# Row maxima of an attention kernel from two bf16 parts, two heads at a time as row tiles of 64, last in each step

## The chip, the cores and the metric

The kernel runs on one core of one Trainium2 chip. The metric is device microseconds for one execution of the whole program, the median of the timed runs. The engines are named as in the profile: PE is TensorE (PEld its weight loads), ACT is ScalarE, DVE is VectorE, POOL is GpSimd and SP is SyncE, which issues most of the DMAs.

## What is computed

The input x is 8 batches of 1024 tokens by 256 features. Two layers follow one another; each normalises x and adds two branches to it, a causal attention with 16 heads of 16 features, and a mixture of eight experts of which each token uses two. Layer 0 has two matrices per expert with a relu between, layer 1 has one. Cut to what matters here:

```python
xn = _layernorm(x)
x = x + attention0(xn) + experts0(xn)     # (8, 1024, 256)
xn = _layernorm(x)
x = x + attention1(xn) + experts1(xn)
# attention: scores = Q K^T / sqrt(16), causal; p = exp(scores - m) with m the largest
# score of the row; result = (p V / sum p) Wo^T. 16 heads of 16 features.
```

The subtracted m only keeps the exponentials in range: it cancels in the quotient.

## The kernel before, in words

The work is 16 runs (`NR`), one per batch and layer; two batches alternate. All runs lie on one list of steps. A run has 48 steps (`NU`), and its preparation reaches up to 45 steps ahead of them, so that it is mixed into the steps of the run before. In every step each engine issues its part of several stages in a fixed order, written out in the five functions `step(g)`; `at_step` and tables like `PROJ`, `VALUES`, `XT`, `Y`, `TURN` say which stage has work in which step.

**Attention.** Heads are taken in four groups of four (`NG`, `GH`), queries in two halves of 512 columns (`CH`): 8 sets per run. A unit is one set with one tile of 128 keys; 16 units belong to the first half and 32 to the second, of 512 to 128 query columns, so 48 units, one per step. For one unit and each of the four heads j, PE multiplies keys by queries (`scores`, L1147) into a bank of PSUM, ACT takes the exponential into `probs` (`exponentials`, L722), POOL cuts the diagonal (`causal`, L621), and one step later PE multiplies by the values (`attend`, L1210): the four heads as four column tiles of 32, in fp32, which is two instructions per head, eight in all.

**Three bf16 parts.** Q and K are split after the projection (L1290) into three bf16 parts, stored to DRAM (`store_parts`, L454) and loaded back by `load_stack` (L464) as stacks of 96 rows: the six products of parts that count, 16 rows each. Two more rows (`SROWS` is 98) hold ones in the keys and the negated row maximum, in two parts, in the queries, so that `scores` gives the score less the maximum.

**Row maxima.** They are found ahead of time, with queries as rows: `maxima` (L1160) multiplies the 96 rows for one head, one tile of 128 queries and up to 512 keys into a bank `pmx`, and DVE takes the largest (`maximum`: L875 for whole blocks, L879 with the causal mask for those on the diagonal). There are 192 such pieces per run, four in every step (`PER_STEP`), beginning 12 steps before the run's first unit (`MAX0`). When a set is complete, at step `TURN`, DVE negates and splits the maxima (`split_maxima`, L1042, L1043), PE transposes them (`turn_maxima`, L1222), DVE copies them to `mT` (L1049), and SP writes them into the stack of queries (`load_maxima`, L492).

**Banks.** PSUM has eight banks: four in a ring `pmx` (maxima, projection, sets, transposed maxima, output projection; DVE reads most of them), three in a ring `pst` (scores, transposed tokens, expert results, values, transposed x; ACT reads them), and `po`. The k-th use of a ring waits until the use three (or four) places before it has been read. `uses()` counts the uses in the order in which PE makes them.

**The order in a step of PE** was: tokens of an expert tile transposed (`turn_tokens`, L1168, every second step), then for each head j its piece of the maxima and its scores; `hidden` (L1179, layer 0) after the scores of head 0; ahead of the scores of head 2 the work of `XT`, `PROJ`, `VALUES` and `Y`; ahead of those of head 3 `expert_out` (L1194); then sets and maxima turned (L1228, L1222), `attend` of the unit before, and rare work. In short, with M for a piece of the maxima and S for scores:

```
tokens, M0 S0 hidden, M1 S1, M2 (XT PROJ VALUES Y) S2, M3 expert_out S3, set, turn, attend(g-1)
```

ACT reads in the same order. DVE took the four maxima with the other work between them (routing of the experts, `combine`, statistics, `split_projection`), then `attention_output` and `turn_maxima`.

Of the kernel before, what the change touches and what calls it, by code (L numbers as in the profile page):

```python
# [39 lines left out]
SROWS = STACK + MROWS  # L40
# [3 lines left out]
BLOCKS = ((0, 3), (0, 2), (0, 1)), ((0, 3), (1, 3), (2, 3))  # L44
# [22 lines left out]
def pieces_of(n):  # L67

    c = n // NG
    return [(j, t, a, min(a + BANK, (t + 1) * P)) for a in range(0, (c + 1) * BANK, BANK)  # L70
            for j in range(GH) for t in range(c * HT, (c + 1) * HT)]
# [5 lines left out]
TURN = [MAX0 + (max(i for i, (m, _) in enumerate(PIECES) if m == n) + 1) // PER_STEP for n in range(NSETS)]  # L77
# [19 lines left out]
GATE_PLACES = [0, 2, 3] + list(range(8, 21)) + list(range(24, 38))  # L97
# [84 lines left out]
def uses():  # L182

    mx, st = {}, {}
    for g in range(BEGIN, NR * NU + END - NU):
        if tile_turned(g):
            st["tokens", *tile_turned(g)] = len(st)
        work = maxima_at(g)
        turns = at_step(g, TURN)
        for j in range(GH):  # L190
            for q, n, k in work[j:j + 1]:
                mx["max", q, n, k] = len(mx)
# [9 lines left out]
            if j == 3 and tile_out(g):  # L202
                st["out", *tile_out(g)] = len(st)
            if unit(g):
                st["unit", *unit(g), j] = len(st)
            if j == 0 and tile_hidden(g):
                st["hidden", *tile_hidden(g)] = len(st)
        for q, n in set_ended(g):
            mx["set", q, n] = len(mx)
        for n, q in turns:  # L210
            mx["turn", q, n] = len(mx)
# [6 lines left out]
        for _, q in at_step(g, [INVERSE]):  # L218
            mx["rows", q] = len(mx)
    return mx, st  # L220
# [5 lines left out]
def attention_moe_kernel(nc, A, out):  # L226
    ctx = ExitStack()
    with ctx:
# [95 lines left out]
        qk_dram = nc.dram_tensor("qk_parts", (2, CH, NG, 2, 3, DH * GH, BANK), BF16, kind="Internal").ap()  # L324
# [59 lines left out]
        k_ones = sem("k_ones")  # L384
        dve_done = sem("dve_done")
# [46 lines left out]
        def _(sp):  # L432
# [16 lines left out]
            def store_parts(q, c, tile):  # L449
                for m in range(2):  # L450
                    sp.wait_ge(parts_ready, parts_no(q, c, 2 * tile + m) + 1)
                    for half_tile in range(2):
                        rows = slice(half_tile * DH * GH, (half_tile + 1) * DH * GH)
                        sp.dma_start(qk_dram[q % 2, c, 2 * tile + half_tile, m].rearrange("a p t -> p a t"),  # L454
                                     parts[rows, tile, m]).then_inc(qk_stored[tile], 16)

            def load_stack(q, n, m, buf, s):
                c, g = n // NG, n % NG
                sp.wait_ge(qk_stored[g // 2], (q * CH + c + 1) * 64)
                src = qk_dram[q % 2, c, g, m].rearrange("a (d h) t -> (a d) (h t)", h=GH)  # L460
                row = 0
                for a, b in BLOCKS[m]:
                    rows = (b - a) * DH
                    sp.dma_start(buf[row:row + rows].rearrange("p h t -> p (h t)"),  # L464
                                 src[a * DH:b * DH]).then_inc(s, 16)
                    row += rows
# [21 lines left out]
            def load_maxima(q, n):  # L488
                sp.wait_ge(mx_read, mx_done("turn", q, n))
                for a in range(MROWS):  # L490
                    row = qs[STACK + a:STACK + a + 1, set_no(q, n) % QRING].rearrange("p h (n q) -> p (h n) q", q=P)
                    sp.dma_start(row, mT[a * GH * HT:(a + 1) * GH * HT, :]).then_inc(mrow_loaded, 16)  # L492
# [75 lines left out]
        def _(pool):  # L568
# [114 lines left out]
            for g in PROGRAM:  # L683
                step(g)
                if g == DEVIATIONS[1]:
                    pool.wait_ge(rstd_ready, CH)
                    link(pool.memset(k_second[STACK:P].bitcast(F32), TWO_ONES))
                    pool.sem_inc(k_ones, 1)

        @block.scalar  # L690
        def _(act):
# [65 lines left out]
            def high_parts(q, c, n):  # L757
                need(act, qk_stored[n // 2], (q * CH + c) * 64)
# [28 lines left out]
            def step(g):  # L787
# [8 lines left out]
                if unit(g):  # L796
                    exponentials(*unit(g), 1)
# [8 lines left out]
                if unit(g):  # L806
                    exponentials(*unit(g), 2)
                if tile_out(g):
                    take_result(*tile_out(g))
                if unit(g):  # L810
                    exponentials(*unit(g), 3)
# [23 lines left out]
        def _(dve):  # L835
# [203 lines left out]
            def split_maxima(q, n):  # L1039
                dve.wait_ge(mx_read, mx_done("max", q, n, len(pieces_of(n)) - 1))  # L1040
                m = GH * HT
                link(dve.tensor_scalar(mparts[:, 0:m], rmax[:, n % 2], -1.0, None, ALU.mult))  # L1042
                dve.scalar_tensor_tensor(out=mparts[:, m:2 * m], in0=rmax[:, n % 2], scalar=-1.0, in1=mparts[:, 0:m],  # L1043
# [21 lines left out]
            def step(g):  # L1065
                work = maxima_at(g)
                for n, q in at_step(g, TURN):
                    split_maxima(q, n)
                for m in range(4):
                    for piece in work[m:m + 1]:  # L1070
                        maximum(*piece)
                    if m == 1:
                        for c in range(CH):
                            for a, q in at_step(g, STATS[c]):
                                statistics(q, c, a)
                            for a, q in at_step(g, NORMALISE[c]):
                                normalise(q, c, a)
                        for a, q in at_step(g, COMBINE):
                            combine(q, a)
                    if m == 3:  # L1080
                        for part, q in at_step(g - 1, FIND):
                            find_slots(q, part)
                    for part, place_at in enumerate(GATE_PLACES):
                        for q in [run_at(g, GATES + place_at // 4)]:
                            if q is not None and place_at % 4 == m:
                                gates(q, part)
                    if m == 2:
                        for (c, n), q in at_step(g, PROJ):
                            split_projection(q, c, n)
                        for b, q in at_step(g, Y):  # L1090
                            add_attention(q, b)
# [6 lines left out]
                for _, q in at_step(g, [INVERSE]):  # L1098
                    take_rows(q)

# [16 lines left out]
            dve.memset(k_first[STACK:P].bitcast(F32), TWO_ONES).then_inc(k_ones, 1)  # L1117
# [8 lines left out]
        def _(pe):  # L1126
# [10 lines left out]
            def scores(q, u, j):  # L1137
# [3 lines left out]
                if (q, u, j) == (0, 0, 0):  # L1141
                    pe.wait_ge(k_ones, 2)
                if j == 0 and k == 0:
# [3 lines left out]
                pe.matmul(ps[:, 0:w], keys[0:SROWS, j, k % HT * P:(k % HT + 1) * P],  # L1147
                          qs[0:SROWS, set_no(q, n) % QRING, j, a:a + w], start=True, stop=True).then_inc(st_full, 1)

            def maxima(q, n, k):  # L1150
                j, t, a, b = pieces_of(n)[k]
                if k == 0:
                    pe.wait_ge(q_loaded[set_no(q, n) % QRING], (set_no(q, n) // QRING + 1) * 48)
                    if n < NG:
                        pe.wait_ge(k_first_loaded[n], (q + 1) * 48)
                if k == GH * HT:
                    pe.wait_ge(k_second_loaded[second_no(q, n) % KRING], (second_no(q, n) // KRING + 1) * 48)
# [153 lines left out]
            def step(g):  # L1311
                work = maxima_at(g)
# [81 lines left out]
```

## Time and profile before

| | |
|---|---|
| median of 3 runs | 3087.09 us (3080.8 to 3089.62) |
| span of the profiled execution, first to last instruction | 3081.5 us |
| granted clock of TensorE, mean | 0.993 |
| PE busy | 2982.1 us (97%) |
| DVE busy | 2421.1 us (79%) |
| ACT busy | 1972.9 us (64%) |
| POOL busy | 1191.8 us (39%) |

The profiled execution has no time listed apart from the three; its span lies 5.6 us under their median, and 0.7 us over the fastest. Busy time of PE runs from a matmul's first column to the modelled end of its last, and matmuls overlap; so 97% does not say how densely columns follow one another. For that one reads the distance between the starts of two matmuls.

### The profile page before, as it was taken

Reading aid. Unit: us, or ns where it says so; the run is one execution under the profiler, and the core shown is the slowest. Engines: PE = TensorE matmul, PEld = TensorE weight load, DVE = VectorE, ACT = ScalarE, POOL = GpSimd, SP = SyncE. Lnnn points to the kernel's source line nnn. Section 1 sums busy time; section 2 is a strip of 40 time slices with the busy share of each in tenths; the row PEclk is TensorE's granted clock in tenths of the full one; section 3 lists DMA queues with packets and bytes.
Section 4 is the critical chain, followed back from the end, with each engine's and each line's share of the span. In section 5 each row is a group of like instructions: output and inputs, shape, how many; then the busy total and the mean of one; then the engine's idle time right before and its main releaser. Section 6 shows DMA issues by size and latency. Waiting matters only on the chain.

```text
span 3081.5 us, 62739 instructions
## 1 busy us (share of the span) xinstructions
PE 2982.1 (97%) x19312; PEld 1582.3 (51%) x19312; DVE 2421.1 (79%) x7517; ACT 1972.9 (64%) x4954; POOL 1191.8 (39%) x1424
## 2 busy tenths in 40 slices
PE   6999999999999999999999999999999999999998
PEld 3555545444565554545455555454545556544443
DVE  7777788887777878888777887878888777787884
ACT  2666666666666666666666666666666666666665
POOL 3325234252523525335252342534435243252533
PEclk8999999999999999999999999999999999999999
DMA  5766455363655645446374554635547465453642
GB/s 166 208 180 198 133 152 156 109 191 115 187 170 145 178 136 162 132 123 186 110 211 140 166 165 134 176 110 152 178 117 212 138 176 161 126 164 109 170 137 66
DMA packets 276876, 473.27 MB, mean 154 GB/s; under 512 B 52960, under 2 KB 185792, under 8 KB 274496
## 3 DMA queue, kind: packets, MB, share of 16 engines
q1 hardware_dynamic: 236928, 379.48, 40.9%
q0 software_dynamic: 29952, 81.83, 10.2%
q10 hardware_dynamic: 9664, 7.93, 0.9%
q8 instruction: 159, 2.61, 0.4%
q14 instruction: 173, 1.42, 0.2%
HBM read 344.19 MB, written 130.03 MB: 154 GB/s over the span
## 4 chain that ended last, share of the span: by engine, by line
PE 81%; DVE 10%; issue 4%; ACT 3%; POOL 1%; DMA 0%; ACTq 0%; DVEq 0%; POOLq 0%
PE po L1210 17%; PE pmx L1160 15%; PE pst L1147 13%; PE pst L1194 10%; PE pmx L1290 6%; PE pst L1179 5%; DVE pmx L879 4%; PE pst L1301 4%; PE pmx L1249 3%; PE pst L1168 3%; PE pmx L1228 2%; PE pst L1216 2%; DVE rmax L875 1%; ACT probs L722 1%; ACT oraw L751 1%
## 5 line engine op out<-in xcount | busy, mean ns | idle before, releaser
L722 ACT ACTIVATE probs<-pst 128x512 f32<-128x512 f32 (+3 forms) x3072 | 1401.8, 497 | 413.5 <-PE pst L1147 409.7
L621 POOL TENSOR_SCALAR_AFFINE_SELECT probs<-probs 128x512 f32<-128x512 f32 x512 | 326.7, 638 | 1464.7 <-ACT probs L722 1463.6
L875 DVE TENSOR_REDUCE rmax<-pmx 128x1 f32<-128x512 f32 x1024 | 671.1, 683 | 127.6 <-PE pmx L1160 121.0
L1147 PE MATMUL pst<-qs,k_first 98*128 98x512 bf16 (+3 forms) x2048 | 688.6, 342 | 8.7 <-ACT probs L722 4.3
L1160 PE MATMUL pmx<-k_first,qs 96*128 96x512 bf16 (+2 forms) x2048 | 668.0, 343 | 16.1 <-DVE rmax L879 5.0
L879 DVE CUSTOM_DVE_ANT_0 pmx<-pmx,mask,rmax 128x128 f32<-128x128 f32 (+3 forms) x1024 | 534.5, 555 | 162.7 <-PE pmx L1160 152.9
L1210 PE MATMUL po<-probs,v 128*32 128x512 f32 (+3 forms) x6144 | 657.5, 500 | 4.2 <-POOL probs L621 4.1
L879 DVE CUSTOM_DVE_ANT_0 pmx<-pmx,mask 128x128 f32<-128x128 f32 (+3 forms) x1024 | 483.4, 510 | 125.7 <-PE pmx L1160 124.5
L594 POOL DMA_INDIRECT xg<-xn_rows,rows_of x368 | 357.9, 973 | 95.7 <-issue 51.4
L1160 PEld LDWEIGHTS pmx<-k_first,qs 96*128 96x128 bf16 x2048 | 198.6, 98 | 348.0 <-issue 122.5
L1160 PE MATMUL pmx<-k_second,qs 96*128 96x128 bf16 (+3 forms) x1024 | 304.2, 301 | 17.5 <-DVE otok L1016 8.7
L1147 PE MATMUL pst<-qs,k_second 98*128 98x512 bf16 (+3 forms) x1024 | 300.3, 301 | 3.0 <-ACT probs L722 2.2
L608 POOL DMA_INDIRECT yk<-y_slots,slot x256 | 244.9, 957 | 123.2 <-DVE x L1036 46.3
L1147 PEld LDWEIGHTS pst<-qs,k_first 98*128 98x128 bf16 x2048 | 199.5, 98 | 178.0 <-ACT probs L722 50.7
L879 DVE DVE_READ_ACCUMULATOR2_ANT rmax<- 128x1 f32 x2048 | 288.5, 141 | 0.0
L744 ACT ACTIVATE ys<-pst 128x256 f32<-128x256 f32 x368 | 142.8, 388 | 181.1 <-PE pst L1194 137.4
L1290 PE MATMUL pmx<-xnT,wqk 128*128 128x512 f32 x512 | 247.6, 607 | 7.3 <-DVE rmax L875 6.5
L1210 PEld LDWEIGHTS po<-probs,v 128*32 128x32 f32 x6144 | 121.1, 108 | 219.9 <-issue 171.2
L727 ACT ACTIVATE xgT<-pst 128x256 f32<-128x256 f32 x368 | 142.6, 387 | 119.7 <-PE pst L1168 117.2
L627 POOL TENSOR_TENSOR parts<-rest,parts 128x512 bf16<-128x512 f32 x128 | 148.8, 1163 | 178.1 <-ACT parts L766 178.1
L761 ACT ACTIVATE parts<-pmx 128x512 bf16<-128x512 f32 x128 | 76.4, 597 | 191.8 <-PE pmx L1290 191.8
L1194 PE MATMUL pst<-wt,hT 128*128 128x256 f32 x736 | 194.7, 386 | 3.2 <-ACT probs L722 3.2
(143 smaller groups left out, 3626.4 us busy)
## 6 DMA issues: line engine op xcount, KB each, us to landing
wt<-w_tiles SPq DMA_DIRECT2D x161, 513.0 KB
qk_parts<-parts SPq DMA_DIRECT2D x256, 192.0 KB
y_slots<-ys SPq DMA_DIRECT2D x368, 128.0 KB
wt<-w_tiles SPq DMA_DIRECT2D x184, 256.0 KB
qs<-qk_parts SPq DMA_DIRECT2D x128, 192.0 KB
xn_rows<-xn SPq DMA_DIRECT2D x16, 1024.0 KB, 6.4
qs<-qk_parts SPq DMA_DIRECT2D x128, 128.0 KB
k_first<-qk_parts SPq DMA_DIRECT2D x64, 192.0 KB, 3.8
```

Of the source, the lines that this page charges most:

```text
L594: pool.indirect_dma_start(out=xg[:, m % XRING], out_offset=None, in_=xn_dram[q % 2], in_offset=bass.IndirectOffsetOnAxis(ap=rows_of[:, q % ...
L608: pool.indirect_dma_start(out=yk[:, m % GRING], out_offset=None, in_=y_dram[q % 2], in_offset=bass.IndirectOffsetOnAxis(ap=slot[:, q % 2, ...
L621: pool.affine_select(out=tri, in_=tri, compare_op=ALU.is_ge, fill=0.0, base=0, pattern=[[0, GH], [1, P]], channel_multiplier=-1).then_inc( ...
L722: act.activation(probs[:, u % 2, j, 0:w], ps[:, 0:w], ACT.Exp, scale=DH ** -0.5).then_inc(st_read, 1)
L875: dve.tensor_reduce(rmax0[:, col:col + 1], src, AX_X, ALU.max).then_inc(mx_read, 1)
L879: dve.tensor_tensor_reduce(out=src, in0=src, in1=mask[:, BANK - (b - a):BANK], op0=ALU.add, op1=ALU.max, scale=1.0, scalar=rmax0[:, col:co ...
L1147: pe.matmul(ps[:, 0:w], keys[0:SROWS, j, k % HT * P:(k % HT + 1) * P], qs[0:SROWS, set_no(q, n) % QRING, j, a:a + w], start=True, stop=Tru ...
L1160: pe.matmul(bk[:, 0:b - a], qs[0:STACK, set_no(q, n) % QRING, j, t % HT * P:(t % HT + 1) * P], keys[0:STACK, j, 0:b - a], start=True, stop ...
L1179: mm = pe.matmul(ps[:, j * P:(j + 1) * P], wt[:, m % WRING, a:a + P], xgT[:, m % 2, k], start=(k == 0), stop=(k == KD - 1))
L1194: mm = pe.matmul(ps[:, 0:D], src[:, m % 2, k], wt[:, m % WRING, a:a + D], start=(k == 0), stop=(k == KD - 1))
L1210: mm = pe.matmul(po[HS * j:HS * (j + 1), BANK - w:BANK], v[:, q % 2, k, col:col + HS], probs[:, u % 2, j, 0:w], start=(k == 0), stop=(u in ...
L1290: mm = pe.matmul(ps[:], wqk[l][:, m, k, tile * P:(tile + 1) * P], xnT[:, k, c * BANK:(c + 1) * BANK], start=(k == 0), stop=(k == KD - 1))
```

## The change

Four things change together.

1. **The maxima use two of the three parts.** The products of the upper two parts of Q with the upper two of K are four of the six blocks, 64 rows (`MAIN`). `maxima` now multiplies these 64 rows alone. `scores` still uses all six blocks.
2. **Two heads stand beside each other.** Heads 0 and 1 of a group (side 0) have the 64 rows at partitions 0 to 63, the other 32 rows (`REST`) at 64 to 95 and the rows of the maximum at 96 and 97. Heads 2 and 3 (side 1) are mirrored: rows of the maximum at 0 and 1, zeros to 31, the 32 rows at 32 to 63, the 64 rows at 64 to 127; their scores multiply 128 rows in place of 98. The pieces are ordered so that two that follow one another are the same tile of a head of side 0 and of one of side 1; and a step on the diagonal has tiles 0 and 3, or 1 and 2.
3. **The maxima stand last in each step**, on PE behind `attend`, and on DVE behind everything else. `attend` is moved behind the turned sets, the output's transposes and the rare work. XT, PROJ, VALUES and Y are moved behind the scores of head 0, on PE and ACT. Scores 1, 2 and 3 follow one another, with only `expert_out` before the last. `TURN` is one step later.
4. **Loads and stores.** A stack is loaded by six DMAs of 32 rows (16 outer rows, two parts each) in place of three of 48, 32 and 16 rows; a part of a tile is stored by one DMA in place of two. The two DMAs of the maxima write two rows of two heads each, in place of one row of four heads.

```
tokens, S0 hidden (XT PROJ VALUES Y), S1, S2, expert_out S3, set, turn, attend(g-1), M0 M1 M2 M3
```

```diff
+MAIN, REST = 4 * DH, 2 * DH
+SIDES = (0, 1), (2, 3)
+MAIN_AT, REST_AT, MAX_AT = (0, P - MAIN), (MAIN, P - MAIN - REST), (STACK, 0)
+SCORE_ROWS = (STACK + MROWS, P)
...
-            for j in range(GH) for t in range(c * HT, (c + 1) * HT)]
+    return [(side[i], c * HT + t, a, min(a + BANK, (c * HT + t + 1) * P)) for a in range(0, (c + 1) * BANK, BANK)
+            for i in range(len(SIDES[0])) for two in ((0, 3), (1, 2)) for t in two for side in SIDES]
...
-TURN = [MAX0 + (max(i for i, (m, _) in enumerate(PIECES) if m == n) + 1) // PER_STEP for n in range(NSETS)]
+TURN = [MAX0 + 1 + (max(i for i, (m, _) in enumerate(PIECES) if m == n) + 1) // PER_STEP for n in range(NSETS)]
...
 load_stack
-                for a, b in BLOCKS[m]:
-                    rows = (b - a) * DH
-                    sp.dma_start(buf[row:row + rows].rearrange("p h t -> p (h t)"),
-                                 src[a * DH:b * DH]).then_inc(s, 16)
+                for side, heads in enumerate(SIDES):
+                    dst = buf[:, heads[0]:heads[-1] + 1].rearrange("p h t -> p (h t)")
+                    for half in range(2):
+                        row = MAIN_AT[side] + half * 2 * DH
+                        two = (src[side, :, 0:2] if m == 0 else
+                               src[side, :, 1 + half].unsqueeze(1).broadcast_to([DH, 2, len(heads) * BANK]))
+                        sp.dma_start(dst[row:row + 2 * DH], two).then_inc(s, 16)
+                    sp.dma_start(dst[REST_AT[side]:REST_AT[side] + REST], src[side, :, 0:3:2]).then_inc(s, 16)
...
 maxima (PE)
-                pe.matmul(bk[:, 0:b - a], qs[0:STACK, set_no(q, n) % QRING, j, t % HT * P:(t % HT + 1) * P],
-                          keys[0:STACK, j, 0:b - a], start=True, stop=True).then_inc(mx_full, 1)
+                main = slice(MAIN_AT[j // len(SIDES[0])], MAIN_AT[j // len(SIDES[0])] + MAIN)
+                pe.matmul(bk[:, 0:b - a], qs[main, set_no(q, n) % QRING, j, t % HT * P:(t % HT + 1) * P],
+                          keys[main, j, 0:b - a], start=True, stop=True).then_inc(mx_full, 1)
...
 step (PE)
                 for j in range(GH):
-                    for piece in work[j:j + 1]:
-                        maxima(*piece)
-                    if j == 2:
+                    if j == 3 and tile_out(g):
+                        expert_out(*tile_out(g))
+                    if unit(g):
+                        scores(*unit(g), j)
+                    if j == 0:
+                        if tile_hidden(g):
+                            hidden(*tile_hidden(g))
                         for (c, k), q in at_step(g, XT):
                             turn_x(q, c, k)
...
-                if unit(g - 1):
-                    attend(*unit(g - 1))
...
+                if unit(g - 1):
+                    attend(*unit(g - 1))
+                for piece in maxima_at(g):
+                    maxima(*piece)
```

At the start DVE and POOL set a few more rows to zero and to ones (`qs`, `k_first`, `k_second`) than before.

## Rows read from the trace of the kernel before

**Rows 1.** the page: its head, busy time of PE, and the chain that ended last

```profile
span 3081.5 us, 62739 instructions
...
PE 2982.1 (97%) x19312; PEld 1582.3 (51%) x19312; DVE 2421.1 (79%) x7517; ACT 1972.9 (64%) x4954; POOL 1191.8 (39%) x1424
...
PE 81%; DVE 10%; issue 4%; ACT 3%; POOL 1%; DMA 0%; ACTq 0%; DVEq 0%; POOLq 0%
```

**Rows 2.** timeline of PE from 1740 us: start us, us, engine line op, tiles

```profile
1741.29 0.38 PE L1147 MATMUL pst<-qs,k_first 98*128 98x512 bf16 x1
1741.60 1.06 PE L1210 MATMUL po<-probs,v 128*32 128x512 f32 x8
1742.60 0.23 PE L1160 MATMUL pmx<-k_first,qs 96*128 96x128 bf16 x1
1742.66 0.38 PE L1147 MATMUL pst<-qs,k_second 98*128 98x512 bf16 x1
...
1744.49 0.38 PE L1160 MATMUL pmx<-k_first,qs 96*128 96x512 bf16 x1
1744.71 0.39 PE L1147 MATMUL pst<-qs,k_second 98*128 98x512 bf16 x1
...
1749.98 1.88 PE L1290 MATMUL pmx<-xnT,wqk 128*128 128x512 f32 x4
1751.69 0.27 PE L1147 MATMUL pst<-qs,k_second 98*128 98x256 bf16 x1
```

**Rows 3.** PE groups by form: busy us, mean ns of one, idle before

```profile
L1160 PE MATMUL pmx<-k_first,qs 96*128 96x512 bf16 x1280 | 468.6, 381 | 6.1 <-DVE rmax L879 3.3 <-DVE otok L1016 2.6
...
L1160 PE MATMUL pmx<-k_second,qs 96*128 96x512 bf16 x256 | 97.5, 381 | 10.0 <-DVE otok L1016 8.7 <-DVE rmax L879 1.0
```

**Rows 4.** timeline of the last steps, in which no maxima are left

```profile
3051.51 0.82 PE L1147 MATMUL pst<-qs,k_first 98*128 98x512 bf16 x3
3052.00 2.07 ACT L722 ACTIVATE probs<-pst 128x512 f32<-128x512 f32 x4 [0.39 <-PE pst L1147]
...
3052.65 0.39 PE L1147 MATMUL pst<-qs,k_first 98*128 98x512 bf16 x1 [0.32 <-ACT probs L722]
...
3052.97 1.07 PE L1210 MATMUL po<-probs,v 128*32 128x512 f32 x8
...
3060.49 0.34 PE L1147 MATMUL pst<-qs,k_second 98*128 98x128 bf16 x3
...
3061.14 0.23 PE L1147 MATMUL pst<-qs,k_second 98*128 98x128 bf16 x1 [0.32 <-ACT probs L722]
```

**Rows 5.** ACT groups by form

```profile
L722 ACT ACTIVATE probs<-pst 128x512 f32<-128x512 f32 x1536 | 864.0, 606 | 180.5 <-PE pst L1147 180.4
...
L727 ACT ACTIVATE xgT<-pst 128x256 f32<-128x256 f32 x368 | 142.6, 387 | 119.7 <-PE pst L1168 117.2
...
L735 ACT ACTIVATE hT<-pst,wt 128x128 f32<-128x128 f32 x368 | 115.0, 363 | 69.3 <-PE pst L1179 68.8 <-PE pst L1147 0.6
...
L751 ACT ACTIVATE oraw<-po 128x512 f32<-128x512 f32 x128 | 78.3, 612 | 4.4 <-PE po L1210 4.4
```

**Rows 6.** DVE groups by form

```profile
L875 DVE TENSOR_REDUCE rmax<-pmx 128x1 f32<-128x512 f32 x1024 | 671.1, 683 | 127.6 <-PE pmx L1160 121.0
...
L1042 DVE TENSOR_SCALAR mparts<-rmax 128x16 bf16<-128x16 f32 x128 | 44.9, 351 | 3.8
...
L1043 DVE SCALAR_TENSOR_TENSOR mparts<-rmax,mparts 128x16 bf16<-128x16 f32 x128 | 42.9, 335 | 4.4
```

**Rows 7.** who PE waited for: us in total, times, longest us

```profile
PE pmx L1160 <- DVE rmax L879: 13.0, 32, 0.8
...
PE pmx L1160 <- DVE otok L1016: 11.4, 23, 0.7
```

**Rows 8.** busy time of each engine in one stretch: us, busy us (x instructions)

```profile
1500.00:1700.00 200.00, 195.61 (x1287) 106.08 (x1285) 154.78 (x481) 130.69 (x331) 74.72 (x88) 0.99 0.55 163
```

**Rows 9.** timeline of SP's queue: a stack loaded by three DMAs

```profile
1501.81 1.31 SPq L464 DMA_DIRECT2D k_second<-qk_parts  x3
```

More of the change, by code:

```diff
@@ L96 @@
 GATES = -26
-GATE_PLACES = [0, 2, 3] + list(range(8, 21)) + list(range(24, 38))
+GATE_PLACES = [0, 2, 3] + list(range(8, 20)) + [19] + list(range(24, 38))
 GATE_ROWS = GATES + 5
@@ L187, in uses @@
             st["tokens", *tile_turned(g)] = len(st)
-        work = maxima_at(g)
-        turns = at_step(g, TURN)
         for j in range(GH):
-            for q, n, k in work[j:j + 1]:
-                mx["max", q, n, k] = len(mx)
-            if j == 2:
+            if j == 3 and tile_out(g):
+                st["out", *tile_out(g)] = len(st)
+            if unit(g):
+                st["unit", *unit(g), j] = len(st)
+            if j == 0:
+                if tile_hidden(g):
+                    st["hidden", *tile_hidden(g)] = len(st)
                 for (c, k), q in at_step(g, XT):
@@ L201, in uses @@
                     mx["y", q, b] = len(mx)
[L202 to L207, printed above, removed]
         for q, n in set_ended(g):
             mx["set", q, n] = len(mx)
-        for n, q in turns:
+        for n, q in at_step(g, TURN):
             mx["turn", q, n] = len(mx)
@@ L219, in uses @@
             mx["rows", q] = len(mx)
+        for q, n, k in maxima_at(g):
+            mx["max", q, n, k] = len(mx)
     return mx, st
@@ L805, in step @@
                     take_values(q, t)
[L806 to L811, printed above, removed]
+                for j in range(1, GH):
+                    if j == 3 and tile_out(g):
+                        take_result(*tile_out(g))
+                    if unit(g):
+                        exponentials(*unit(g), j)
                 for _, q in at_step(g, [GATES + 1]):
@@ L1065, in step @@
             def step(g):
-                work = maxima_at(g)
                 for n, q in at_step(g, TURN):
                     split_maxima(q, n)
[L1069 to L1091, printed above, removed]
+                for c in range(CH):
+                    for a, q in at_step(g, STATS[c]):
+                        statistics(q, c, a)
+                    for a, q in at_step(g, NORMALISE[c]):
+                        normalise(q, c, a)
+                for a, q in at_step(g, COMBINE):
+                    combine(q, a)
+                for part, q in at_step(g - 1, FIND):
+                    find_slots(q, part)
+                for part, place_at in enumerate(GATE_PLACES):
+                    for q in [run_at(g, GATES + place_at // 4)]:
+                        if q is not None:
+                            gates(q, part)
+                for (c, n), q in at_step(g, PROJ):
+                    split_projection(q, c, n)
+                for b, q in at_step(g, Y):
+                    add_attention(q, b)
                 for q, n in set_ended(g):
@@ L1311, in step @@
             def step(g):
-                work = maxima_at(g)
                 if tile_turned(g):
@@ L1326, in step @@
                             project_output(q, b)
-                    if j == 3 and tile_out(g):
-                        expert_out(*tile_out(g))
-                    if unit(g):
-                        scores(*unit(g), j)
-                    if j == 0 and tile_hidden(g):
-                        hidden(*tile_hidden(g))
                 for q, n in set_ended(g):
```

71 lines of the change are left out of this document (40 added, 31 removed).

## The prediction

> **What bounds the kernel now.** I read the page's head first, then the chain, then the distances between the starts of matmuls, then the waits. PE is busy 97% of the span, and 81% of the chain that ended last is PE [rows 1]. Busy time alone doesn't prove that PE is full, since ends overlap; the starts do. A matmul of 512 bf16 columns is followed 0.22 us later by the next (1744.49 to 1744.71), one of 128 columns after 0.06 us [rows 2], so columns stream at 0.43 ns each without a gap. The waits that the profile gives PE are small: its two largest on DVE within the steady part are 13.0 and 11.4 us in all [rows 7]. DVE has room, 155 of 200 us in a typical stretch, and ACT more, 131 of 200 [rows 8]. So PE's instruction stream sets the pace, and what the change takes from it or adds to it counts fully, waits included.
>
> **The maxima, halved.** There are 192 pieces in each of 16 runs, 3072 in all. Half of them have 512 columns (1280 and 256) [rows 3]; the others have 384, 256 or 128, 512 of each by the tiling of the diagonal; the mean is (1536 x 512 + 512 x (384 + 256 + 128)) / 3072 = 384 columns. That is 3072 x 384 / 512 x 0.22 = 507 us of PE. The trace shows no row tiles; its nearest rows are the column tiles of `attend`: eight fp32 matmuls of 512 columns in 1.00 us (1741.60 to 1742.60) [rows 2], where one takes 1.71 / 4 = 0.43 us (1749.98 to 1751.69) [rows 2], so four run beside one another and the group costs little more than two. I take pairs as fully side by side: -253 us. Bounds: 0 if they run one after another, -253.
>
> The Trainium skill ("TensorE: Matmul & The Clock Gate", on packing small matmuls) gives 3.07 times the speed for four row tiles. An estimate by that page, 0.77 of the ideal, would make pairs 1.53 times as fast, a saving of 176 us and a sum 77 us higher than mine; no row here shows row tiles, and the column tiles come nearer to the ideal.
>
> **One more change of the array's shape per step.** Before `attend` the distance from a 512-column score is 0.31 us (1741.29 to 1741.60) where 0.22 is usual; behind it 1.00 us go where two passes take 0.86 [rows 2]. So entering or leaving the tiled shape costs 0.09 to 0.14 us. Before there were two such changes per step (into `attend`, out of it); now there are three (into it, into row tiles, out of them). 768 steps x 0.09 = +69 us; bounds 0 and 108.
>
> **Scores that follow one another.** This is the largest cost. The scores' ring has three banks, so score 3 waits until ACT has read score 0. Before, three pieces of maxima lay between scores 0 and 3 and covered that. In the last steps of the program no maxima are left, and the new order can be seen there: scores 0 to 2 start at 3051.51, score 3 at 3052.65, 1.14 us later, with the wait put down to ACT; 3 x 0.22 = 0.66 is streaming, 0.48 us is wait. With 128 columns it is 0.65 us (3060.49 to 3061.14), of which 0.18 streams: again 0.47 [rows 4]. It is one chain: 0.49 us from score 0's start to ACT's (3051.51 to 3052.00) [rows 4], then 606 ns of exponential [rows 5]. What of this is covered elsewhere? In steps with PROJ (8 of 48) or Y (4) PE multiplies for 1.7 us or more behind score 0 into the other ring: no wait. In the other 36 there is none or a stage whose own bank takes a place in the ring of three. Tokens (387 ns to read) come ahead of scores 0 and 1, and hold up score 2; `hidden` (two relus of 363 ns) [rows 5], transposed x and the values hold up score 3; `expert_out` waits itself for score 0. Worked out with the same latencies each gives 0.4 to 0.55 us. So 36 x 16 = 576 steps x 0.48 = +276 us; bounds 0.35 and 0.6 each, 200 and 345.
>
> In layer 0 `expert_out` falls into the odd steps, where ACT often has a set (612 ns) [rows 5] or the middle part of a projection between exponentials 0 and 1. Score 3 waits for exponential 1 there. About 16 steps in each of 8 runs x 0.3 us = +38 us; bounds 0 and 60.
>
> **The transposed maxima wait for DVE.** DVE now gets its four pieces at once at the end of a step, and needs up to 4 x 0.683 = 2.7 us for them, then 0.351 + 0.335 us for the split [rows 6]: some 3.4 us into PE's next step. PE reaches `turn_maxima` after tokens, four scores and their wait, 1.7 us in layer 1, and 0.86 later in layer 0; nothing passes it, not even `attend`, which is now behind it. Y or the values cover three of the eight such steps of a run. For the other five I take 1.2 us (layer 1) and 0.4 us (layer 0), on average 0.5 over all 128: +64 us; bounds 0 and 130. Before, DVE took the maxima as they came, and `attend` was still behind.
>
> **What comes back.** The waits on DVE of rows 7 came from maxima taken one by one; with a slower step they go: -24 us; bounds 0 and -90, since some hide under modelled ends.
>
> **Edits at nothing.** Scores of side 1 with 128 rows in place of 98 stream the same columns. Six DMAs per stack cost SP twice as much, 1.31 us for three [rows 9], so 16 stacks take 42 us of SP's queue in a run of 190; stores, weights and maxima queued behind them come 1.3 us later, with two steps or more to spare. If that cover goes, PE waits for `mrow_loaded`, up to 1.3 us in 128 steps. The zeroed rows cost DVE a few us at the start. DVE's arithmetic is the same.
>
> **Sum**, on the span: 3081.5 - 253 + 69 + 276 + 38 + 64 - 24 = 3251.5, and the 5.6 us by which the median lies over it: **3257 us**, 5.5% slower. The gain on PE is real but ACT's latency, which the maxima used to cover, comes out into the open.
>
> **Rivals.**
> *Faster: the experts' work covers the scores' gap.* Place: between scores 0 and 3 in the 36 steps. If tokens, `hidden` and `expert_out` covered it as the maxima did, the 276 and 38 would go, and the sum is 2943 us. It decides below (253 - 69 - 64 + 24) / 576 = 0.25 us per step, all extras in layer 0 left out; the rows show 0.48. For it: 46 of 48 steps have such work. Against it: each such result takes a place in the same ring and ACT's time. Chance 0.09.
> *DVE becomes the bound.* Combining, routing and maxima meet in a third of the steps, and DVE is at 155 of 200 before [rows 8]. If it ends last in 16 steps of each run by 0.4 us more, that is 102 us: 3359 us. Against it: the step gets longer, so its share falls to about 74% (2421 of 3257). The Trainium skill ("TensorEngine Tiling (Array Packing)", on the PSUM bottleneck) says that tiling speeds up TensorE but not the emptying of PSUM, which may become the limit. Chance 0.13.
> *The row tiles don't run side by side*, so the change doesn't do what it says: +253, 3510 us. Against it: the column tiles do. Chance 0.04.
> *No difference*, by waits of half the size and twice the recovered time: 0.04.
>
> **How the numbers follow.** My forecast has the remaining 0.70. What a measurement can tell from no change is 0.3%, 9 us. Faster 0.09 is the first rival, same 0.04, slower 0.87 the rest. The range takes the bounds of the terms not all at one end: 3130 (less wait at scores and turns, more recovered) to 3370 (with the DVE rival and pairs at less than twice). It leaves out the faster rival, the serial tiles and small tails.
>
> **What the profile after would show.** Two maxima of side 0 and 1 start within some 0.06 us, and the four of a step take half the former distance. Scores 0 to 3 of a plain step have 1.14 us from first to last, with PE's wait on L722 at some 0.48 us, hundreds of times. The transposed maxima wait for DVE's split, about 1 us in layer 1. PE's busy share falls by several points and DVE's to about 75%. The forecast is wrong if the gap before score 3 is under 0.25 us on average, if the maxima don't shorten, or if PE waits most for DVE's maxima or for loads.

## The result, and the profile after

The changed kernel takes 3332.87 us (3327.84 to 3338.35, 4 runs); the kernel before, run beside it, 3085.03 us. The ratio is 1.0803, with a 95% interval of 1.0784 to 1.0822: 8% slower, 248 us. I had forecast 3257 us (+170 us against 3087) and a range of 3130 to 3370.

The page of the changed kernel: head, busy time, the main DMA queue, and the chain that ended last.

```profile
span 3329.4 us, 63266 instructions
...
PE 3002.3 (90%) x19312; PEld 1423.6 (43%) x19312; DVE 2366.8 (71%) x7520; ACT 1950.8 (59%) x4954; POOL 1190.8 (36%) x1426
...
q1 hardware_dynamic: 268160, 379.51, 36.4%
...
PE 70%; ACT 13%; DVE 10%; issue 5%; POOL 1%; DMA 0%; SPq 0%; ACTq 0%; DVEq 0%; POOLq 0%
```

Against [rows 1], PE is 90% busy in place of 97%, and ACT holds 13% of the chain where it held 3%: PE now waits, and mostly for ACT. The main DMA queue carries 379.5 MB as before, and its 31,232 more packets took no more time (36.4% of 3329 us in place of 40.9% of 3081). DVE has lost little work (2366.8 us busy against 2421.1).

PE's timeline, one part of it; columns are start, length of the group (modelled end), line, tiles, and idle time before it with what ended it. L1167 are maxima (L1160 before), L1153 scores (L1147), L1217 `attend`, L1175 tokens, L1186 `hidden`, L1201 expert results.

```profile
1747.62 0.61 PE L1167 MATMUL pmx<-k_first,qs 64*128 64x512 bf16 x4
1748.16 0.44 PE L1175 MATMUL pst<-ident,xg 128*128 128x128 f32 x2
1748.43 0.28 PE L1153 MATMUL pst<-qs,k_first 98*128 98x128 bf16 x2
1749.07 0.23 PE L1153 MATMUL pst<-qs,k_first 128*128 128x128 bf16 x1 [0.36 <-ACT xgT L735]
1749.33 1.10 PE L1201 MATMUL pst<-wt,hT 128*128 128x256 f32 x4
1750.27 0.22 PE L1153 MATMUL pst<-qs,k_first 128*128 128x128 bf16 x1
...
1751.53 0.39 PE L1153 MATMUL pst<-qs,k_first 98*128 98x512 bf16 x1
1751.75 1.06 PE L1186 MATMUL pst<-xgT,wt 128*128 128x128 f32 x8
1752.65 0.60 PE L1153 MATMUL pst<-qs,k_first 98*128 98x512 bf16 x2
1753.59 0.39 PE L1153 MATMUL pst<-qs,k_first 128*128 128x512 bf16 x1 [0.34 <-ACT hT L743]
1753.91 0.43 PE L1217 MATMUL po<-probs,v 128*32 128x128 f32 x8
```

*The row tiles work.* The four maxima of 512 columns take from 1747.62 to 1748.16, 0.54 us: two times 0.22 us of columns, and 0.09 for the change of shape at their end. Before, each took 0.22 us [rows 2]. Over the trace the two of a pair start 3 ns apart (median of the starts). *The change of shape costs what [rows 2] said*, 0.09 us.

*The scores wait.* In the first step of this cut tokens are transposed, scores 0 and 1 start at 1748.43, and score 2 only at 1749.07: it needs the bank of the tokens, which ACT reads late (ACT xgT). In the next step, with `hidden`, scores 1 and 2 start at 1752.65, and score 3 at 1753.59 in place of 1753.09: it waits for `hT`. The plain steps at the end of the program are as in [rows 4]:

```profile
3299.35 0.82 PE L1153 MATMUL pst<-qs,k_first 98*128 98x512 bf16 x3
3299.84 2.07 ACT L730 ACTIVATE probs<-pst 128x512 f32<-128x512 f32 x4 [0.39 <-PE pst L1153]
...
3300.49 0.39 PE L1153 MATMUL pst<-qs,k_first 128*128 128x512 bf16 x1 [0.32 <-ACT probs L730]
```

Again 1.14 us from score 0 to score 3 (3299.35 to 3300.49), of which 0.66 is streaming.

Who PE waited for, and busy time in the stretch of [rows 8]:

```profile
PE pst L1201 <- ACT probs L730: 44.8, 136, 0.4
PE pmx L1229 <- DVE mparts L1050: 31.4, 42, 1.5
PE pst L1153 <- ACT hT L743: 27.5, 78, 0.6
PE pst L1153 <- ACT xgT L735: 23.2, 64, 0.4
...
PE pst L1153 <- ACT probs L730: 15.0, 50, 0.7
PE pmx L1167 <- DVE otok L1021: 14.2, 15, 1.8
```

```profile
1500.00:1700.00 200.00, 179.85 (x1142) 80.10 (x1141) 149.34 (x471) 117.84 (x295) 74.18 (x88) 1.00 0.47 144
```

The waits of [rows 7] had been for DVE's maxima one by one, 13.0 and 11.4 us. Now expert results and scores wait for ACT, the transposed maxima (L1229) for DVE's split 31.4 us, and DVE's `attention_output` (otok) still holds up maxima, 14.2 us. Busy time of PE hides part of a wait behind modelled ends, so these rows show who, not how much.

How much comes from the starts. I took in each trace the time from every matmul's start to the next one's and added it up by what the first of the two is; each row adds up to the whole of PE's stream, waits and changes of shape included:

| us, start to next start | before | order_only | same_side | after |
|---|---|---|---|---|
| scores | 620 | 950 | 932 | 987 |
| maxima | 585 | 545 | 609 | 416 |
| tokens and expert results | 431 | 446 | 466 | 465 |
| `attend` | 608 | 608 | 609 | 610 |
| all else | 822 | 825 | 828 | 832 |
| first to last matmul | 3066 | 3374 | 3444 | 3310 |

The two in the middle are experiments. Maxima lost 169 us from before to after, and scores gained 367.

### The profile page after: what moved, and what is told of

It is laid out like the page before. It is cut to its first block, busy times and chain, and to the rows that moved or that the text cites. A ratio compares the mean times of both kernels' runs of the same rounds, so it can differ in the third digit from the quotient of the medians.

```text
span 3329.4 us, 63266 instructions
## 1 busy us (share of the span) xinstructions
PE 3002.3 (90%) x19312; PEld 1423.6 (43%) x19312; DVE 2366.8 (71%) x7520; ACT 1950.8 (59%) x4954; POOL 1190.8 (36%) x1426
## 3 DMA queue, kind: packets, MB, share of 16 engines
q1 hardware_dynamic: 268160, 379.51, 36.4%
## 4 chain that ended last, share of the span: by engine, by line
PE 70%; ACT 13%; DVE 10%; issue 5%; POOL 1%; DMA 0%; SPq 0%; ACTq 0%; DVEq 0%; POOLq 0%
PE po L1217 16%; PE pst L1201 10%; PE pmx L1167 10%; PE pst L1153 9%; PE pmx L1297 6%; PE pst L1186 5%; ACT probs L730 4%; PE pmx L1256 3%; PE pst L1175 3%; DVE rmax L880 3%; PE pst L1308 3%; DVE pmx L884 2%; ACT xgT L735 2%; PE pmx L1235 2%; ACT hT L743 2%
## 5 line engine op out<-in xcount | busy, mean ns | idle before, releaser
L730 ACT ACTIVATE probs<-pst 128x512 f32<-128x512 f32 (+3 forms) x3072 | 1361.0, 496 | 594.4 <-PE pst L1153 582.2
L880 DVE TENSOR_REDUCE rmax<-pmx 128x1 f32<-128x512 f32 x1024 | 634.7, 682 | 206.2 <-PE pmx L1167 205.4
L1153 PE MATMUL pst<-qs,k_first 128*128 128x512 bf16 (+7 forms) x2048 | 613.5, 344 | 79.8 <-ACT hT L743 19.6
L884 DVE CUSTOM_DVE_ANT_0 pmx<-pmx,mask,rmax 128x128 f32<-128x128 f32 (+3 forms) x1024 | 505.3, 555 | 243.9 <-PE pmx L1167 243.3
L1217 PE MATMUL po<-probs,v 128*32 128x512 f32 (+3 forms) x6144 | 658.7, 501 | 3.5 <-POOL probs L627 3.5
L1153 PEld LDWEIGHTS pst<-qs,k_first 98*128 98x128 bf16 (+1 forms) x2048 | 194.3, 97 | 398.8 <-issue 101.9
L1167 PE MATMUL pmx<-k_first,qs 64*128 64x512 bf16 (+3 forms) x2048 | 313.4, 345 | 12.7 <-DVE rest L1063 7.1
L1153 PE MATMUL pst<-qs,k_second 98*128 98x512 bf16 (+7 forms) x1024 | 251.2, 303 | 31.3 <-ACT xgT L735 10.9
L1201 PE MATMUL pst<-wt,xgT 128*128 128x256 f32 x736 | 201.1, 396 | 44.3 <-ACT probs L730 32.6
L1167 PEld LDWEIGHTS pmx<-k_first,qs 64*128 64x128 bf16 x2048 | 76.9, 94 | 372.8 <-issue 198.1
L1201 PE MATMUL pst<-wt,hT 128*128 128x256 f32 x736 | 201.7, 396 | 37.1 <-ACT probs L730 12.2
L1186 PE MATMUL pst<-xgT,wt 128*128 128x128 f32 x1472 | 195.8, 276 | 2.5 <-DMA wt<-in_b 2.5
L1217 PEld LDWEIGHTS po<-probs,v 128*32 128x32 f32 x6144 | 121.2, 108 | 173.1 <-issue 114.2
```

The lines of the kernel that those rows point to most:

```text
L730: act.activation(probs[:, u % 2, j, 0:w], ps[:, 0:w], ACT.Exp, scale=DH ** -0.5).then_inc(st_read, 1)
L880: dve.tensor_reduce(rmax0[:, col:col + 1], src, AX_X, ALU.max).then_inc(mx_read, 1)
L884: dve.tensor_tensor_reduce(out=src, in0=src, in1=mask[:, BANK - (b - a):BANK], op0=ALU.add, op1=ALU.max, scale=1.0, scalar=rmax0[:, col:co ...
L1153: pe.matmul(ps[:, 0:w], keys[0:rows, j, k % HT * P:(k % HT + 1) * P], qs[0:rows, set_no(q, n) % QRING, j, a:a + w], start=True, stop=True) ...
L1167: pe.matmul(bk[:, 0:b - a], qs[main, set_no(q, n) % QRING, j, t % HT * P:(t % HT + 1) * P], keys[main, j, 0:b - a], start=True, stop=True) ...
L1186: mm = pe.matmul(ps[:, j * P:(j + 1) * P], wt[:, m % WRING, a:a + P], xgT[:, m % 2, k], start=(k == 0), stop=(k == KD - 1))
```

## Experiments

They ran in three groups, each with the kernel before beside it (3085.5 us for experiments 1, 2, 4 and 5, 3081.1 us for 3 and 6 to 8, 3083.0 us for 9 and 10).

**1. The order alone (order_only).** The changed kernel's order of every step, with the stacks, loads, 96 rows and full array of before.

```diff
-                rows = SCORE_ROWS[j // len(SIDES[0])]
+                rows = SROWS
...
-                main = slice(MAIN_AT[j // len(SIDES[0])], MAIN_AT[j // len(SIDES[0])] + MAIN)
+                main = slice(0, STACK)
...
(load_stack, store_parts, load_maxima, split_maxima and the memsets as before)
```

> The new order alone: maxima last in each step on PE and DVE, the other stages behind score 0, but the 96-row stacks, the full array and the loads of the kernel before. Theory (the order costs; row tiles only give back): it lacks the saving of 253 us and the 69 us of one more change of shape, so 3333 + 253 - 69 = 3517 us, 432 us over the kernel before. Rival (the mirrored stacks, their many small loads or the row tiles cause the loss): near 3085 to 3150. PE's distance from score 0 to score 3 in a plain step of 512 columns is 1.14 us.

Measured: 3391.02 us (3388.17 to 3391.27), ratio 1.0993 (1.0975 to 1.1011). PE's timeline:

```profile
1753.68 0.72 PE L1158 MATMUL pmx<-k_first,qs 96*128 96x256 bf16 x4
1754.24 0.27 PE L1144 MATMUL pst<-qs,k_first 98*128 98x256 bf16 x1
...
1763.32 0.60 PE L1144 MATMUL pst<-qs,k_first 98*128 98x512 bf16 x2
1764.26 0.39 PE L1144 MATMUL pst<-qs,k_first 98*128 98x512 bf16 x1 [0.34 <-ACT hT L739]
1764.58 0.43 PE L1208 MATMUL po<-probs,v 128*32 128x128 f32 x8
```

The order alone costs 306 us, more than the whole change, so the loads and stacks of the change are not its cause; the rival falls. It is 126 us less than I expected, and since the expectation was the changed kernel plus 253 less 69, this points to pairs that give less than that. In the table scores have 330 us more than before and maxima 40 less. The step at 1763.32 shows where: 0.94 us from score 1 to score 3, which waits for ACT's relu, where two scores stream for 0.44. Four maxima, of 1280 columns together (a merged row names the first one's columns alone), take 0.56 us here (1753.68 to 1754.24) on the full array.

**2. No pairs (same_side).** The pieces are ordered so that the four of a step are all of one side. The four of a step then have 128, 512, 256 and 384 columns, or 512 each, where the changed kernel has pairs of one width. All else is the changed kernel.

```diff
-            for i in range(len(SIDES[0])) for two in ((0, 3), (1, 2)) for t in two for side in SIDES]
+            for side in SIDES for i in range(len(SIDES[0])) for two in ((0, 3), (1, 2)) for t in two]
```

> The changed kernel with its pieces in another order: the four maxima of a step are all of one side, so that no two matmuls that follow one another use different row tiles; everything else as in the changed kernel. Theory (pairs of opposite sides run fully beside one another and save 253 us): 3333 + 253 = about 3586 us; a little less, 3540, if waits take part of it up. Rival (the 64 rows alone, or PE's waits, make the pairing worth little): within 60 us of 3333. The four maxima of a step then start 0.22 us apart at 512 columns in place of two by two.

Measured: 3468.75 us (3465.45 to 3473.13), ratio 1.1253 (1.1234 to 1.1272). Four maxima of 128, 512, 256 and 384 columns, and what follows:

```profile
1748.95 0.76 PE L1167 MATMUL pmx<-k_first,qs 64*128 64x128 bf16 x4
1749.64 0.44 PE L1175 MATMUL pst<-ident,xg 128*128 128x128 f32 x2
```

They take 0.69 us, with the change of shape; 1280 columns at 0.43 ns are 0.55, +0.09. So they stand behind one another, but the kernel is only 136 us slower than the paired one: neither the 207 to 253 us of the theory nor the rival's 60 at most. The table splits that: maxima 193 us more, scores 55 us less. In the paired kernel PE comes to the end of its block sooner and finds a bank that DVE has not yet read: the fourth matmul starts 0.08, 0.13 and 0.09 us after the third on average (pieces of 512, of 128 and 512, and of 256 and 384 columns), where 0.003 is the median. That is some 77 us in 768 steps, and it lies where something else has just taken a place in the ring of four: 38 us in the 123 steps with a projection ahead of the block, 19 us in 49 with a set, but 5.5 us in the 389 steps with maxima alone. The 55 us behind scores stand ahead of other users of that ring: the projection starts 24 us later behind its score, the transposed maxima 17, the output projection 14.

From order_only to same_side, 78 us more, one changes the stacks, the loads, the 64 rows, the row tiles without pairs, and the order of the pieces: 768 x 0.092 = 71 us of shape changes, and 368 x 0.055 = 20 us at the tokens, whose first transpose takes 165 ns to the second's start behind a tiled shape and some 110 else, account for all of it; scores have 18 us less. Mirrored stacks and twice as many load DMAs cost nothing that shows.

**3. One more bank for the scores (ring34).** `MXRING, STRING = 3, 4` in place of 4, 3.

> The changed kernel with four banks in the ring of scores and three in the ring of maxima. It is for the distance between scores, not for the total. Theory (score 3 waits for the bank that ACT reads): in plain steps of 512 columns score 3 starts 0.66 us after score 0 in place of 1.14, and PE's waits for ACT fall by more than half. The fourth maximum then waits for DVE to have read the first, about 0.9 us in every step, so the whole gets slower: 3400 to 3800 us. Rival (the distance is ACT's pace or an issue cost and not the bank): the distance stays at 1.14.

One run: 3565.82 us. PE's timeline and its longest waits:

```profile
2004.98 0.39 PE L1153 MATMUL pst<-qs,k_first 98*128 98x512 bf16 x1
2005.21 1.06 PE L1186 MATMUL pst<-xgT,wt 128*128 128x128 f32 x8
2006.10 0.82 PE L1153 MATMUL pst<-qs,k_first 98*128 98x512 bf16 x3
2006.85 1.07 PE L1217 MATMUL po<-probs,v 128*32 128x512 f32 x8
2007.85 0.44 PE L1167 MATMUL pmx<-k_second,qs 64*128 64x128 bf16 x3
2008.59 0.39 PE L1167 MATMUL pmx<-k_second,qs 64*128 64x512 bf16 x1 [0.30 <-DVE rmax L884]
2008.90 0.44 PE L1175 MATMUL pst<-ident,xg 128*128 128x128 f32 x2
```

```profile
PE pmx L1167 <- DVE rmax L884: 165.5, 428, 0.9
PE pmx L1167 <- DVE rmax L880: 139.4, 249, 0.7
```

Score 0 at 2004.98, then `hidden`, then scores 1 to 3 from 2006.10, and `attend` at 2006.85: 0.75 us for three scores' 0.66 and the 0.09 of the change of shape. Score 3 waits for nothing, where the same step of the changed kernel has 0.5 us of wait (1752.65 to 1753.59). Start to next start, scores fall from 987 to 688 us, near the 620 of before, and the profile's waits of PE for ACT from 168 to 59 us in all. In the plain steps at the end of the program, where no maxima stand between, the same holds:

```profile
3532.39 1.04 PE L1153 MATMUL pst<-qs,k_first 98*128 98x512 bf16 x4
3533.36 1.06 PE L1217 MATMUL po<-probs,v 128*32 128x512 f32 x8
```

Four scores and the change of shape take 0.97 us, without a gap; score 3 starts 0.66 us after score 0 in place of 1.14. So the gap is the wait for the bank, and neither ACT's pace nor the cost of an issue. The price is as foretold: the fourth maximum waits for DVE (2007.85 to 2008.59), and maxima go from 416 to 986 us.

**4. Transposed maxima behind attend (turn_late).**

```diff
-                for n, q in at_step(g, TURN):
-                    turn_maxima(q, n)
...
                 if unit(g - 1):
                     attend(*unit(g - 1))
+                for n, q in at_step(g, TURN):
+                    turn_maxima(q, n)
```

> The changed kernel with the transposed maxima moved on PE from ahead of attend to behind it, nothing else. Theory (PE waits there for DVE's split, as much as the sum's 64 us or the 36 us that the starts show): 3333 - 36 to -64 = 3270 to 3300 us, and PE's wait for DVE mparts, 31 us in the profile, gone. Rival (DVE's lateness only moves on to the maxima behind): 3333 within 15 us, with the wait now at the maxima.

Measured: 3334.39 us (3333.17 to 3341.5), ratio 1.0820 (1.0802 to 1.0838): no difference. PE's wait for mparts is no longer among its nine longest, scores have 38 us less (949) and maxima 26 more (442), and the maxima's own wait for DVE's copy of the transposed ones (mT) rises from 2.8 to 10.5 us. The rival was right: the wait is DVE's lateness, and it moves on.

**5. The maxima between scores 1 and 2 (mid_two).** On PE the block of four moves there, on DVE ahead of `attention_output`.

```diff
 step (PE)
+                    if j == 2:
+                        for piece in maxima_at(g):
+                            maxima(*piece)
...
-                for piece in maxima_at(g):
-                    maxima(*piece)
```

> The changed kernel with the block of four maxima moved on PE from the end of the step to between scores 1 and 2, and on DVE ahead of the sets and the transposed maxima. Theory (the loss is ACT's latency laid open, and any work between the scores covers it): the waits of scores 2 and 3 and of the expert results go (about 336 us), the transposed maxima no longer wait (50), one more change of the array's shape costs 69: 3333 - 336 - 50 + 69 = 3016 us, under the kernel before. Rival A (DVE, which now gets the maxima in a lump, sets the pace): over 3150 us with PE waiting for DVE. Rival B (the loss lies in the pairs or the loads): about 3333 + 69.

Measured: 3263.08 us (3260.86 to 3265.56), ratio 1.0582 (1.0565 to 1.0600). The covered waits went as expected: scores have 747 us in place of 987, though a change of shape (71 us) now stands behind score 1. But maxima have 609 us in place of 416:

```profile
PE pmx L1168 <- DVE rest L1064: 129.5, 124, 2.3
PE pmx L1168 <- DVE x L1031: 26.2, 47, 2.6
```

Four places behind the projection in the ring of four stands the fourth maximum, and PE comes to it before ACT and DVE have split the projection (rest). Rival A's total came true, and by its mechanism in part: what is waited for is a DVE instruction, which itself waits for ACT; DVE was not full (73% busy).

**6, 7. PROJ and Y moved from there (proj_after_scores, proj_after_attend).** From mid_two, PROJ and Y go behind score 3, or behind `attend`, on all three engines.

```diff
-                        for (c, n), q in at_step(g, PROJ):
-                            project(q, c, n)
...
+                for (c, n), q in at_step(g, PROJ):
+                    project(q, c, n)
+                for b, q in at_step(g, Y):
+                    project_output(q, b)
```

> The kernel with the maxima between scores 1 and 2 (3263 us), with PROJ and Y moved on PE, ACT and DVE from behind score 0 to behind score 3. Theory (what remained there was the ring of four: the fourth maximum waits until DVE has read the projection, which came just ahead of it; 222 us by the starts): that wait goes, the projection waits up to 0.6 us for DVE to have read the first maximum in some of 12 steps, about 60 us in all: 3263 - 222 + 60 = about 3100 us. Rival (DVE's total work sets the pace): over 3200 us, with the wait moved to other maxima.

> The same with PROJ and Y behind attend. Theory: attend's 1 us covers DVE's reading of the maxima, so the projection doesn't wait either: 3263 - 222 = about 3040 us, under the kernel before (3085). Rival (DVE's total work sets the pace): over 3200 us. Second rival (the projection is now so late that ACT's reading of it holds up the exponentials of the next step): 3100 to 3150, with waits at scores 1 and 2.

Measured: 3179.69 us (3174.97 to 3186.47), ratio 1.0313 (1.0292 to 1.0335), and 3230.00 us (3229.57 to 3234.09), ratio 1.0483 (1.0465 to 1.0500). PE's waits in the first, then in the second:

```profile
PE pmx L1236 <- DVE rmax L885: 40.6, 30, 2.6
PE pmx L1298 <- DVE rmax L881: 18.8, 15, 1.3
...
PE pmx L1254 <- DVE rmax L881: 15.7, 21, 1.3
```

```profile
PE pmx L1168 <- DVE rest L1064: 73.0, 124, 0.9
PE pmx L1236 <- DVE rmax L885: 45.4, 37, 2.7
```

Both are faster than mid_two by less than foretold, 83 and 33 us in place of 163 and 222. The first lies between its theory and its rival; the second has its rival's total, over 3200 us, but DVE is 73% busy there, so its total work is not what sets the pace. In the first the sets (L1236), the projection (L1298) and the output projection (L1254) now wait for DVE's maxima; in the second the fourth maximum of the next step still finds the projection unread. The first is the best of the new kernels, and 3% over the kernel before.

**8. No pairs in that order (unpaired_mid).** proj_after_attend with the order of pieces of experiment 2.

> As the last one, with the four maxima of a step all of one side, so that none run beside one another. Theory (with the waits out of the way, PE is the bound and the pairing is worth its full 253 us): 253 us over the last one, about 3290. Rival (the pairing is worth only what it gave at the end of the step, 136 us): about 3175.

Measured: 3326.20 us (3320.29 to 3326.65), ratio 1.0786 (1.0768 to 1.0804): 96 us over its paired twin, where the theory had 253 and the rival 136: the pairing is worth still less here.

**9, 10. attend between scores 2 and 3 (attend_mid, attend_mid_unpaired).** From the changed kernel; of the edit, PE's part for `attend` and the tokens is shown.

```diff
+                    if j == 3 and unit(g - 1):
+                        attend(*unit(g - 1))
...
-                if unit(g - 1):
-                    attend(*unit(g - 1))
+                if tile_turned(g, -1):
+                    turn_tokens(*tile_turned(g, -1))
                 for piece in maxima_at(g):
```

> The changed kernel with attend of the unit before standing between scores 2 and 3, the tokens of the next step transposed ahead of the maxima at the end, PROJ and Y behind score 1, and ACT's copy of an ended set at the end of the step before. Theory (the loss is ACT's latency between scores, and any work that doesn't itself need the ring of three covers it): attend's 1 us covers score 3 and the expert results, the maxima cover the tokens; about 300 of the 399 us of waits before scores, expert results and what follows the tokens go, one more change of shape per step costs 71: 3333 - 300 + 71 = about 3100 us, less up to 60 for the maxima, projections and turned maxima that now find DVE further on: 3040 to 3110. Rival (attend now comes too early for the exponentials and POOL's causal cut of its own unit): over 3200 us, with PE waiting for POOL or ACT at attend.

> As attend_mid, with the four maxima of a step all of one side, so that none run beside one another. Theory (with few waits left, the pairing is worth its 253 us): 200 to 253 us over attend_mid. Rival (DVE takes up what the pairing gives): 100 to 140 over it, as in the two pairs of kernels measured so far.

Measured: 3297.84 us (3295.66 to 3301.46), ratio 1.0699 (1.0684 to 1.0714), and 3350.99 us (3347.88 to 3354.94), ratio 1.0873 (1.0856 to 1.0890). PE's two longest waits of attend_mid:

```profile
PE pmx L1169 <- DVE otok L1023: 95.9, 126, 2.1
PE po L1219 <- POOL probs L628: 34.4, 69, 1.9
```

The first is some 190 to 260 us over its theory, and has its rival's total. Scores fall from 987 to 781 us, and maxima rise from 416 to 567: with `attend` gone from its place, the block follows the set so closely that it waits for DVE's otok. POOL's cut, the rival, costs 34.4 us in this row, less than that, so the rival's mechanism is the smaller part. The pairing is worth 53 us here, less than both the theory (200 to 253) and the rival (100 to 140) had. In the three orders it takes 193, 165 and 143 us from the maxima, start to next start, and adds 55, 70 and 74 us behind scores.

## Why the prediction was right, point by point

The side, the main cause and the range held: slower, because ACT's latency between scores came into the open. The sum was 78 us low, by one term above all: the saving, which was counted in full. By the experiments the +248 us are 306 for the order, 78 for the row tiles without pairs, and -136 for the pairs.

- *What bounds the kernel.* That PE's stream counts fully held for the waits ahead of scores and the changes of shape that were added, and only for about half of what was taken away.
- *The maxima, halved, -253.* This is the step that failed. "I take pairs as fully side by side" was right on PE (0.54 us for four of 512 columns), but the time did not follow: pairs gave 136 us at the end of the step, 96 and 53 in the two other orders. Of the 253, 60 remained in the maxima themselves, and 55 went into waits behind scores, of projections and transposed maxima for banks that DVE reads. The estimate by the Trainium skill's page ("TensorE: Matmul & The Clock Gate", packing small matmuls), 77 us more, has nearly the measured total but not its cause: in the array pairs took half the time. I had looked for the limit there and priced what DVE does with a sudden block of four banks only at the transposed maxima.
- *One more change of shape, +69.* By the starts 71 (768 x 0.092); experiment 2, where the tokens' 20 come on top because order_only lacks them, gives 78.
- *Scores that follow one another, +276 and +38; transposed maxima, +64; what comes back, -24.* Together 354, and order_only measures 306. I added up, over 25 ns each, what a distance between starts has beyond its columns and a change of shape. Such waits ahead of scores rose from 40 us before to 220 in order_only, those ahead of layer-0 expert results from 13 to 77, and those ahead of layer-1 expert results, which the 36 steps include, from 8 to 77: together 313 where I had 314. The count was right too: in 575 steps, where I had 576, these waits are over 0.25 us. The price by kind of step was less so. With those that were there before, they are 0.57 us on average in steps with tokens alone, 0.50 with `hidden` alone and 0.68 with layer-1 expert results alone, where I had 0.4 to 0.55; so the near-exact total has some luck in it. The 0.48 us of a plain step recurs only in the last steps, where I had read it; ring34 shows its cause. What was mis-sized are the transposed maxima: such waits are 27 us in order_only and 39 in the changed kernel, where I had 64, and turn_late shows that even this was no cost of its place. That is 37 of the 48 us; which term the rest belongs to no run shows.
- *Edits at nothing.* Right for the loads: the wait for `mrow_loaded` does not appear, and the stacks cost nothing between order_only and same_side.
- *The rivals.* "The experts' work covers the scores' gap" is refuted by ring34 and by the rows: tokens and `hidden` are what scores wait for. "Row tiles don't run side by side" is refuted by the starts. "No difference" is refuted by the ratio. "DVE becomes the bound" had more of a point than its 0.13: its 3359 us lie 26 us from the measured time, my 3257 us 76. DVE was 75% busy (149 of 200 us) and not the bound by its total, but banks that it had not yet read took up nearly half of what the pairs gave.
- *What the profile after would show.* Pairs, PE's share and the waits for DVE's split are as said, and DVE is at 71% where I had about 75. The wait of scores for exponentials was to be there hundreds of times; the profile has it 50 times, 15.0 us, and 136 times at the expert results. The other scores wait above all for ACT to have read tokens or `hidden`.

The order was priced 48 us too high, the change of shape 9 us too low and the saving 117 us too high, which makes the 78. That the total lies no further off is luck in part: the first error hid some of the last.

Open: no run separates how the 306 us divide between moving the maxima and moving PROJ, XT, VALUES and Y behind score 0; the mirrored stacks were not run in the old order; and whether some order gives the pairs their 253 us was not found. In proj_after_scores four changes of shape per step in place of two cost 2 x 71 = 141 us, which leaves the pairs at most 112 to give.

## What to carry to other kernels

Before work is taken from between two instructions of a full engine, ask what its time was hiding: here three short matmuls, with the scores between them, covered the 1.1 us that ACT needs to give a bank back, and their going cost more than their halving saved. A small ring of banks makes the order of uses part of the schedule; the price of a new order could be read in the old trace, at its end, where the covering work has run out. And a speed-up of one engine is worth what the neighbour's banks can take, not what the engine saves: here much of the loss stood where the neighbour had yet to read a bank just filled by something else. Measure such a change with the pairing alone undone.

## What the runs showed of the hardware

- Two bf16 matmuls on row tiles 0 to 63 and 64 to 127, into different banks, start 3 ns apart, and a pair of 512 columns takes 0.22 us, as one alone does.
- Entering or leaving a tiled shape costs 92 ns from start to start, the same for column tiles and row tiles, and going from column tiles straight to row tiles costs one such change. Behind it the first of two fp32 transposes takes 165 ns to the next one's start in place of 109 to 113.
- The same block of maxima, in the same array shape and with the same number of instructions, is worth 136, 96 and 53 us by its pairing in three orders of the step, where PE alone would save 253.
